# Row sums of a causal attention kernel: the third tail addition of each head pair taken by TensorE instead of GpSimd

### Which function is being tuned?

```python
wei = jnp.einsum('bhtd,bhsd->bhts', q, k) * scale + bias
wei = jnp.where(causal, wei, -jnp.inf)
wei = jax.nn.softmax(wei, axis=-1)        # divides by the sum of the weights over the keys s
out = jnp.einsum('bhts,bhsd->bhtd', wei, v)
```

### What does the change do?

GpSimd's third addition of each pair (for the last row VectorE's), which adds the fourth key block's weights of the last 128 queries into `tail`, and the semaphore between the second and the third addition are gone. In their place `mix` issues four more matmuls per group of heads at i = 3, which multiply those weights by the ones and accumulate into the last 128 columns of `l_bank`.

```diff
             eng.wait_ge(tail_two, 4 * n + pair + 1)
             eng.tensor_tensor(sums[:, :, P:3 * P], sums[:, :, P:3 * P],
-                              banks[:, 4, :].rearrange("p (h s) -> p h s", h=2), ALU.add).then_inc(tail_three, 1)
-            eng.wait_ge(tail_three, 4 * n + pair + 1)
-            eng.tensor_tensor(sums[:, :, 2 * P:3 * P], sums[:, :, 2 * P:3 * P], banks[:, 1:4:2, 3 * P:4 * P],
-                              ALU.add).then_inc(tail_done, 1)
+                              banks[:, 4, :].rearrange("p (h s) -> p h s", h=2), ALU.add).then_inc(tail_done, 1)
...
                     ins = pe.matmul(l_bank[hh * D:(hh + 1) * D, first:last], ones[:], weights,
-                                    start=True, stop=True, skip_group_check=True)
+                                    start=True, stop=(i == 0), skip_group_check=True)
+                if i == T - 1:
+                    for hh in range(HG):
+                        k, col = block_place(hh % 2, T - i)
+                        ins = pe.matmul(l_bank[hh * D:(hh + 1) * D, SEQ - P:SEQ], ones[:], probs[:, g, hh // 2, k, col:col + P],
+                                        start=False, stop=True, skip_group_check=True)
                 ins.then_inc(mix_done, 1)
```

More of the change, by code:

```diff
@@ L202, in build @@
         tail_two = sem("tail_two")
-        tail_three = sem("tail_three")
         tail_done = sem("tail_done")
```

### What did one profiled run look like?

The page is one execution under the profiler, slowest core; times in us unless marked ns, Lnnn a source line. Parts: engine busy times, 40 slices in busy tenths (PEclk is TensorE's granted clock), DMA queues, the critical chain, the costliest instruction groups (busy, mean ns, idle before and its releaser), DMA issues.

```text
span 903.4 us, 22644 instructions
## 1 busy us (share of the span) xinstructions
PE 847.4 (94%) x7495; PEld 618.3 (68%) x7495; DVE 695.1 (77%) x2860; ACT 679.8 (75%) x1480; POOL 693.8 (77%) x839
## 2 busy tenths in 40 slices
PE   3757999999999999999999999999999999999994
PEld 2644767777777777777777777677777777777653
DVE  4766788877878878878878788878878887878762
ACT  3341788888888888888888888888888888888773
POOL 7100698888888888888888888888888888888850
PEclk9885999999999999999999999999999999999997
DMA  4753666555665556665566655565555665556300
GB/s 160 274 123 71 142 142 141 128 123 131 149 143 118 136 128 140 140 137 128 128 137 149 138 122 128 129 147 130 136 128 129 149 146 128 127 128 138 78 7 12
DMA packets 86715, 116.69 MB, mean 129 GB/s; under 512 B 32772, under 2 KB 36420, under 8 KB 85828
## 3 DMA queue, kind: packets, MB, share of 16 engines
q1 hardware_dynamic: 86600, 115.26, 54.5%
HBM read 9.09 MB, written 4.26 MB: 15 GB/s over the span
## 4 chain that ended last, share of the span: by engine, by line
PE 86%; DVE 5%; DMA 4%; SPq 2%; ACT 2%; issue 1%; DVEq 0%; ACTq 0%
PE m_bank L882 21%; PE s_bank L900 17%; PE o_bank L917 17%; PE b_bank L982 7%; PE l_bank L930 6%; PE b_bank L962 3%; PE a_bank L1001 3%; PE a_bank L951 3%; PE a_bank L952 2%; DMA stack<-nm_low 2%; DVE unused L699 2%; PE m_bank L863 2%; PE a_bank L940 2%; PE a_bank L992 1%; DMA stack<-codes_scratch 1%
## 5 line engine op out<-in xcount | busy, mean ns | idle before, releaser
L699 DVE CUSTOM_DVE_ANT_0 unused<-m_bank,causal 128x512 bf16<-128x512 f32 (+3 forms) x1024 | 456.1, 485 | 142.2 <-PE m_bank L882 134.7
L498 ACT ACTIVATE probs<-s_bank 128x512 f32<-128x512 f32 x640 | 367.4, 602 | 94.3 <-PE s_bank L900 92.0
L882 PE MATMUL m_bank<-stack 98*128 98x512 f32 (+3 forms) x1024 | 298.5, 354 | 15.1 <-DMA stack<-stack 11.8
L426 POOL TENSOR_SCALAR_AFFINE_SELECT probs<-probs 128x640 f32<-128x640 f32 (+2 forms) x384 | 173.0, 482 | 155.6 <-ACT probs L498 155.6
L900 PE MATMUL s_bank<-stack 100*128 100x512 f32 (+3 forms) x1024 | 270.8, 326 | 3.8 <-ACT probs L498 1.8
L882 PEld LDWEIGHTS m_bank<-stack 98*128 98x128 f32 x1024 | 173.3, 193 | 117.6 <-issue 87.8
L310 POOL TENSOR_TENSOR tail<-probs 128x768 f32<-128x768 f32 x124 | 227.5, 1835 | 10.3
L900 PEld LDWEIGHTS s_bank<-stack 100*128 100x128 f32 x1024 | 185.5, 191 | 22.9 <-ACT probs L498 5.0
L917 PE MATMUL o_bank<-probs,values 128*32 128x512 f32 (+3 forms) x2048 | 177.3, 442 | 1.9 <-DVE mixed L738 1.9
L313 POOL TENSOR_TENSOR tail<-tail,probs 128x512 f32<-128x512 f32 x124 | 159.1, 1283 | 9.7
L316 POOL TENSOR_TENSOR tail<-tail,probs 128x256 f32<-128x256 f32 x124 | 91.1, 735 | 9.7
(11 more groups left out here) (110 smaller groups left out, 1011.2 us busy)
## 6 DMA issues: line engine op xcount, KB each, us to landing
stack<-nat SPq DMA_DIRECT2D x768, 128.0 KB, 2.3
stack<-codes_scratch SPq DMA_DIRECT2D x3, 2048.0 KB, 8.8
out_dram<-out_sb SPq DMA_DIRECT2D x32, 128.0 KB, 2.3
probs<-codes_scratch SPq DMA_DIRECT2D x4, 256.0 KB, 5.7
probs<-codes_scratch SPq DMA_DIRECT2D x1, 1024.0 KB, 11.5
stack<-nm_high SPq DMA_DIRECT2D x64, 8.0 KB, 1.8
stack<-nm_low SPq DMA_DIRECT2D x64, 8.0 KB, 1.8
probs<-in_L_attn_Wq_dram SPq DMA_DIRECT2D x2, 64.0 KB, 4.6
```

What stands on the lines that cost most here:

```text
L426: ins = pool.affine_select(out=part, in_=part, compare_op=ALU.is_ge, fill=0.0, base=0, pattern=[[0, width], [1, P]], channel_multiplier=-1)
L498: act.activation(probs[:, g, half, k, :], s_bank[idx % 2][:], ACT.Exp).then_inc(exp_done, 1)
L699: ins = dve.tensor_tensor_reduce(out=unused[:, r % 2, col:col + extent * P], in0=src[:, col:col + extent * P], in1=causal[:, SEQ - extent ...
L882: ins = pe.matmul(dst[:, col:col + extent * P], st[0:ALIBI_ROWS, 0, head, diag:diag + P], st[0:ALIBI_ROWS, 1, head, 0:extent * P], start=T ...
```

### How long did it take before?

| | |
|---|---|
| median of 3 runs | 908.29 us (908.01 to 908.91) |
| the profiled execution | 905.22 us, span 903.4 us |
| TensorE matmul busy | 847.4 us, 94% of the span |
| TensorE weight load busy | 618.3 us, 68% |
| VectorE / ScalarE / GpSimd busy | 695.1 / 679.8 / 693.8 us |
| chain that ended last | TensorE 86%, VectorE 5%, DMA 4% |

### What happened to the run time?

The edit cost 1.2% of the run time.

The changed kernel took 920.62 us (median of 4 runs, 918.41 to 922.86) against 908.6 us of the kernel before on the same chip (908.01 to 913.14). The ratio on record is 1.0116 with a 95% interval of 1.0091 to 1.0142, that is, 8.3 to 12.9 us slower; the two medians lie 12.0 us apart. The profiled execution took 918.41 us and its span is 916.6 us, 13.2 us above that of before.

The account below looks back on a forecast made before the run. TensorE was taken to bound the steady part. 14.1 us for 64 added sets, plus 1 for issue and weight loads, less 0.85 saved at the end, gave about +14 us, or 922.5 us, between 918 and 927.

Parts of the forecast that it names:

- TensorE bounds the kernel there, and GpSimd's relief is worth nothing: Steady part: TensorE is busy 99.85 of 100 us; the 91 us of additions taken off GpSimd lie off the path.
- A set costs 0.22 us: Four added FP32 matmuls per group of heads, after the tail's sums: 0.22 us of TensorE, 64 sets, 14.1 us.
- About 1 us more for issue and weight loads: Some of the 64 added sets may cost a little more on TensorE, about 1 us in all.
- Up to 0.85 us saved at the end: Last row, additions taken as exposed: dropping VectorE's additions of the last two pairs saves up to 0.85 us.
- The way to the other side: Modelled matmul ends hide TensorE's waits for GpSimd or VectorE; added sets fall into them: about 907 us; faster given 0.04.

### Why was the prediction right?

The main cause: TensorE is the bound through the whole steady part, and the change gives it 64 more sets of four matmuls, at 0.21 us each, while what it takes away lay on engines for which TensorE didn't wait there. The only waits of TensorE that are listed between 200 and 800 us of the kernel before are three for a DMA, 1.2 us in all:

```profile
engine line waited for: us in total, times, longest us
PE s_bank L900 <- DMA stack<-nm_low: 1.2, 3, 0.5
```

The period of a row of the batch grew by 0.39 us, from 24.84 to 25.23, and 32 rows make 12.5 us of that; the medians differ by 12.0 us. The forecast was 922.5 us, and 920.62 us was measured.

The profiled pair of executions has 13.2 us more span (903.4 to 916.6), and 64 x 0.21 = 13.4, but that the two meet so closely is luck in part. Up to the sums of the 61st of the 64 groups the pair differs by 9.5 us only (109.53 to 856.18 us before, 109.54 to 865.71 after), less than 60 x 0.21 = 12.6, in part since TensorE waited more for transfers of `nm_low`, the low part of the negated row maxima, before (1.6 us between 115 and 860 us) than after (0.2). From the 62nd group's sums to the last group's it took 19.58 us before and 22.81 after, 3.2 more: the granted clock was at 0.50, the level of 1.2 GHz, from 874 to 876 us before and from 883 to 891 us after. Whether the change has a part in either wasn't tried. Point by point:

- **TensorE bounds the kernel there, and GpSimd's relief is worth nothing: shown.** The kernel without the addition and without the added matmuls took 910.09 us beside 909.9 us of the kernel before (ratio 1.0013, 0.9983 to 1.0043), although GpSimd had 91 us less to do. With the matmuls added and GpSimd's addition kept it took 923.57 us, and the period of a row of the batch was 25.23 us in the steady part, as in the changed kernel, against 24.84 us before. GpSimd, 86% busy before, turned its free time into a longer wait for ScalarE's exponentials, from 155.6 to 269.6 us.
- **A set costs 0.22 us, read off a set of the same shape that the kernel already had: right.** At the new place it is 0.21 us, between the starts of the groups around it, and 0.21 to 0.23 at 62 of the 64 places. With the four matmuls cut to a quarter of their columns a set cost 0.06 us and the kernel 912.65 us; with all four in one block of the array's columns, and so in one part of `l_bank`, a set cost 0.85 us and the kernel 957.49 us in one run. So the price is that of 128 columns of FP32 streaming once for four heads side by side. The Trainium skill gives four passes through the array for true FP32 (page "FP8 and Floating Point Precision", section "TensorE Precision Notes"); an estimate from that page, if a column takes one cycle of the granted 2.4 GHz, is 4 x 128 cycles, 0.213 us, and the traces' 0.21 us agrees. The Trainium skill also says that matmuls which stand in different tiles of the array run at the same time (page "TensorE: Matmul & The Clock Gate", section "Part 3: Packing small matmuls — row/col tiling"); a set's 0.85 us in one block against 0.21 in four agrees.
- **About 1 us more for issue and weight loads: not found.** The 0.21 us hold the eight weight loads of a set already: with 32 columns and as many loads a set cost 0.06 us in all. In the changed kernel four of the eight loads start at 614.75 us, while the tail's sums ahead of them (614.43 to 615.26) still run.
- **Up to 0.85 us saved at the end, where VectorE adds the last row's tails: wrong.** This was the step that failed, a small one. It took the last additions for exposed; the only wait listed in the rows of the tail was that of the logarithm, behind them. But that wait is for TensorE:

```profile
ACT log_sum L538 <- PE l_bank L930: 4.8, 3, 4.0
```

In the kernel before, VectorE's last addition ended at 886.91 us (the row of line 316), and the tail's sums started only at 887.31 us, when TensorE was through with the matmuls ahead of them:

```profile
886.02 1.50 PE L917 MATMUL o_bank<-probs,values 128*32 128x384 f32 x24
...
886.49 0.42 DVE L316 TENSOR_TENSOR tail<-tail,probs 128x256 f32<-128x256 f32 x1
...
887.31 0.86 PE L930 MATMUL l_bank<-tail,ones 128*32 128x384 f32 x8
888.23 0.60 ACT L538 ACTIVATE log_sum<-l_bank 128x512 f32<-128x512 f32 x1 [3.96 <-PE l_bank L930]
```

After the change, at the same place of the last row, the logarithm starts 1.13 us after the tail's sums instead of 0.92 (888.23 less 887.31), which is one more set, and nothing is saved:

```profile
900.29 0.86 PE L926 MATMUL l_bank<-tail,ones 128*32 128x384 f32 x8
...
900.93 0.43 PE L931 MATMUL l_bank<-probs,ones 128*32 128x128 f32 x8
...
901.42 0.60 ACT L534 ACTIVATE log_sum<-l_bank 128x512 f32<-128x512 f32 x1 [4.18 <-PE l_bank L931]
```

- **The way to the other side, that pauses hidden in the modelled ends of the matmuls would take up the added sets, so that about 907 us come out: it falls**, with 910.09 us for the kernel with the addition taken out and no matmul put in, where a pause in wait for GpSimd would have shortened, and with the 0.39 us by which a row grew.

What stays open is small: the timed difference, 8.3 to 12.9 us, lies a little under the trace's 13.2 us. The profiled execution of the kernel before, 905.22 us, was faster than each of its four timed runs (908.01 to 913.14). Executions of one kernel differ by several us (906.6 to 912.66 for 19 runs of the kernel before), and part of it arises ahead of the change: the first sums of a tail started at 109.5 us in the profiled executions before and after, but at 112.9 us in that of the kernel with the addition taken out and no matmul put in. Whether that is all of it wasn't tried.

### What carries over to other kernels?

Work that was moved off an engine which was 86% busy onto one which was 99.85% busy cost its full price here, although the first was relieved of 91 us: price such work on the engine that never waits, by the distance between starts in the steady part and not by the rows' durations. A twin of the added instructions in the same trace gives that price well, if it is spread over the blocks of the array in the same way (0.21 us in four blocks, 0.85 in one). One pair of profiled spans is no proof of a sum, even where they agree: look where in the span the difference lies. A saving at the end counts only if the next instruction is seen to start when the saved one ends; that something downstream waits isn't enough.

### What did the runs show of the hardware?

Nothing here was against expectation, but three numbers may serve again. Eight more matmul instructions with eight weight loads of 32 columns each cost 0.06 us with 32 moving columns, so that, in a stream in which the ones behind and ahead keep TensorE busy, hardly any fixed price per instruction was seen. The last addition of a pair, 128 x 256 FP32, takes 736 ns on GpSimd and 424 on VectorE, a factor of 1.7. The granted clock near the end differs between executions: about 2 us behind two waits of TensorE for ScalarE's exponentials (0.57 and 0.44 us before, 0.58 and 0.45 after) it fell to 0.50, and the stretch between the same two sums of a tail took 11.61 us at a mean of 0.85 before (867.73 to 879.34) and 14.28 us at 0.67 after (877.48 to 891.76), of which a set accounts for 0.21. With the addition taken out and no matmul put in, it stayed at 1.00 from 872 to 888 us, behind waits of 0.66 and 0.45 us.
